# Two attention layers with routed experts: one sequence of ten periods in place of phases per layer

## The chip, the core and the metric

The kernel runs on one core of one Trainium2 chip. The core has five engines: TensorE (PE, with its weight loads shown as PEld), VectorE (DVE), ScalarE (ACT), GpSimd (POOL) and SyncE (SP), which issues most of the transfers. Each engine runs its own list of instructions in order, and the lists meet through semaphores. The metric is the time of one execution on the device in microseconds; the profile adds one execution with every instruction's start and length.

## What is computed

The input is x with 4 batches of 512 tokens of 128 numbers. Two layers follow one another, each with a norm, an attention s and a routed feed-forward g, joined as `x + s * silu(g)`:

```python
xn = _layernorm(x)
s = _L0_attn_ref(xn, ...)        # 16 heads of 8, window of 64 back, 4 value heads
g = _silu(_L0_ffn_ref(xn, ...))  # 8 experts, gelu, the larger index of the top 2
x = x + s * g
xn = _layernorm(x)
s = _L1_attn_ref(xn, ...)        # a second layernorm, windows of 64 that overlap, residual, MLP 128-512-128
g = _silu(_L1_ffn_ref(xn, ...))  # 8 experts, relu, argmax
x = x + s * g
```

In layer 0 q and k are normalised per head; the scores of a token, halved, go through a sigmoid whose mean over the row gives a fitness, and the fitness of all rows, normalised per head, scales the scores ahead of the softmax. So a batch needs two passes over its scores: one for the fitness, one for the weights. In layer 1 the row maxima of the first pass are the shift of the second. The attention of layer 1 ends in an MLP with its own norm and a residual.

## The kernel before

All data of the two layers stays on the chip; only the rows sorted by expert go through device memory. The program is a row of phases, and in each of them every engine has a piece of code of its own, one behind the other in its list: loads, norm (`norm_phase(0)`), routing (`route_phase(0)`), `attention0`, gather and join, the same with 1, `mlp_phase`, last join. Norm and MLP are hardware loops of two turns, with two batches in a turn: `turns` lets each engine drain and report at the end of a turn, and `clear_when_met` on SP waits for all four and clears the semaphores. All constants are loaded by some 40 transfers at the start, and every engine waits for all of them (`loaded`, `LOADS_ALL`).

Routing sorts the 2048 tokens by expert into 24 tiles of 128 rows: VectorE picks the expert and counts (L1439 to L1483, with serial additions over 16 tiles and 8 experts), GpSimd scatters the rows with 16 indirect transfers (L1495). The 24 tiles are 12 groups of two: SP loads the two experts' weights (L448) and the sorted rows (L449), TensorE turns the rows (L461) and multiplies them up (L467), VectorE adds the bias (L501), ScalarE applies Gelu or Relu (L487), TensorE multiplies down (L476), ScalarE copies the result (L493), GpSimd adds the second bias (L509), and SP stores it (L454). After the last group GpSimd gathers the rows back (L1506).

An attention phase runs over periods b = -1 to 4 of 11 steps k. In period b the scores of batch b are made in steps 0 to 7 ("p1": `scores`, and `tanh` and `reduce` in layer 0, `reduce` in layer 1), while batch b-1 has its logits, exponentials and values in steps 3 to 10 ("p2": `logits`, `exp`, `weigh`), and the projections of batch b+1 are made. Steps 7 to 10 of layer 0 also turn the sums of batch b into its fitness (`inverse`, `fitness`, `turned_fitness`, `fit_q`). q, k, and the scaled q are split by VectorE into three bf16 parts, and SP copies the parts into place with 12 transfers each (`pack`, L431). The end of a period is written out behind step 10: the last values, the last turning back and the projections that follow it. The groups of experts stand at fixed steps, in `GROUP_AT`: five in period 0, three each in periods 1 and 2, one in period 3:

```python
        GROUP_AT = {(0, 0): 0, (0, 2): 1, (0, 4): 2, (0, 6): 3, (0, 8): 4, (1, 2): 5, (1, 5): 6, (1, 8): 7,
                    (2, 2): 8, (2, 5): 9, (2, 8): 10, (3, 2): 11}
```

PSUM is used as two slots for scores (`SLOT`), and four single banks: EX and ED for the experts, CT for values and turning back, M for all else. `Bank.take` lets TensorE wait until the reader of a bank's last content is done.

## Time and profile before

| | |
|---|---|
| median of 3 runs | 908.61 us (907.57 to 910.1) |
| profiled execution | 911.61 us, its span 909.8 us |
| TensorE busy, with granted clock | 552.6 us (61%), 0.708 |
| VectorE, ScalarE, GpSimd busy | 355.0, 260.8, 101.7 us |
| transfers | 63.82 MB, 70 GB/s over the span |
| chain that ended last | PE 44%, DVE 13%, issue 13%, SP's queue 10%, ACT 8%, DMA 6% |

The span runs from the first to the last instruction of the execution. A busy TensorE is a time in which at least one matmul was under way, with ends that are modelled. The granted clock is the share of TensorE's full clock, in the mean of a stretch. The chain of work that ended last is followed back from the last instruction, at each step to what released it.

### The profile page before, as it was taken

To read this page: it belongs to the slowest core of one execution; us is meant where nothing else is said; L and a number is where in the kernel's file an instruction comes from. 1 tells how busy PE (TensorE), PEld (TensorE's weight loads), DVE (VectorE), ACT (ScalarE), POOL (GpSimd) and SP (SyncE) were. 2 spreads that over 40 slices of the span, in tenths; PEclk is the share of its full clock that TensorE was granted. 3 is DMA by queue.
4 is the path that set the end of the run, shared out by engine and by line. 5 is a ranking of instruction groups with operands and counts; after the bars stand their busy time and mean duration, and the time that the engine had idled before them with its cause. 6 is when DMAs were issued, how large, how long until landed. Compare 5 with 4: busy or idle time off the path is not lost.

```text
span 909.8 us, 16721 instructions
## 1 busy us (share of the span) xinstructions
PE 552.6 (61%) x7002; PEld 403.7 (44%) x7002; DVE 355.0 (39%) x791; ACT 260.8 (29%) x360; POOL 101.7 (11%) x113
## 2 busy tenths in 40 slices
PE   0263077475777678836364235778887888882644
PEld 0252056354545455413363024666655665561323
DVE  0227137447454645511655404263252233011342
ACT  0112035125454545304210002134232233231322
POOL 1113300000000000060110600000000000015000
PEclk9997578678696886557655558589777765555768
DMA  7100643643632521040000375655237000001001
GB/s 221 48 0 21 116 160 99 162 100 90 111 93 52 106 73 27 1 83 1 1 0 1 81 151 114 149 154 171 74 52 162 16 8 3 11 8 40 1 0 46
DMA packets 53006, 63.82 MB, mean 70 GB/s; under 512 B 11210, under 2 KB 44282, under 8 KB 52922
## 3 DMA queue, kind: packets, MB, share of 16 engines
q1 hardware_dynamic: 50472, 57.04, 27.3%
q0 software_dynamic: 2464, 5.77, 2.3%
q8 instruction: 54, 0.88, 0.4%
q14 instruction: 16, 0.13, 0.1%
HBM read 38.60 MB, written 8.26 MB: 52 GB/s over the span
## 4 chain that ended last, share of the span: by engine, by line
PE 44%; DVE 13%; issue 13%; SPq 10%; ACT 8%; DMA 6%; POOL 3%; another core or an unknown queue 2%; POOLq 0%; DVEq 0%; ACTq 0%
SPq L431 6%; PE ps_turn L467 6%; PE ps_turn L476 4%; DMA xg<-sorted_x 3%; PE ps_proj L1107 2%; PE ps_score L1092 2%; PE ps_score L1404 2%; PE ps_proj L679 2%; PE ps_proj L352 2%; PE ps_score L1066 2%; PE ps_proj L355 2%; POOL moe L1506 2%; PE ps_proj L1410 2%; SPq L204 2%
## 5 line engine op out<-in xcount | busy, mean ns | idle before, releaser
L467 PE MATMUL ps_turn<-xgT,wblock 128*128 128x128 f32 x384 | 74.8, 374 | 17.4 <-ACT xgT L484 17.4
L467 PEld LDWEIGHTS ps_turn<-xgT,wblock 128*128 128x128 f32 x384 | 69.1, 279 | 25.4 <-ACT xgT L484 25.4
L509 POOL TENSOR_TENSOR ys<-ys,wblock 128x256 f32<-128x256 f32 x24 | 17.4, 724 | 466.9 <-ACT ys L493 466.9
L1237 DVE TENSOR_REDUCE gm<-ps_score 128x16 f32<-128x1024 f32 x32 | 39.0, 1223 | 75.6 <-PE ps_score L1066 75.6
L476 PE MATMUL ps_turn<-wblock,hT 128*128 128x128 f32 x384 | 58.9, 316 | 14.3 <-ACT hT L487 14.2
L830 DVE TENSOR_REDUCE gm<-ps_score 128x8 f32<-128x1024 f32 x32 | 39.1, 1223 | 71.0 <-ACT pT L752 70.8
L476 PEld LDWEIGHTS ps_turn<-wblock,hT 128*128 128x128 f32 x384 | 54.4, 226 | 19.5 <-ACT hT L487 18.0
L501 DVE TENSOR_TENSOR hT<-ps_turn,wblock 128x512 f32<-128x512 f32 x48 | 32.8, 690 | 67.5 <-PE ps_turn L467 67.4
L487 ACT ACTIVATE hT<-hT 128x1024 f32<-128x1024 f32 x24 | 25.4, 1056 | 94.5 <-DVE hT L501 94.5
L346 PE MATMUL ps_turn<-ident,xs 128*128 128x128 f32 x32 | 8.7, 435 | 65.6 <-DVE xs L312 65.6
L760 ACT ACTIVATE pT<-ps_score 128x1024 f32<-128x1024 f32 x32 | 32.7, 1024 | 47.9 <-PE ps_score L666 29.3
L1184 ACT ACTIVATE pT<-ps_score 128x1024 f32<-128x1024 f32 x32 | 32.7, 1022 | 46.2 <-PE ps_score L1092 46.0
L752 ACT ACTIVATE pT<-ps_score 128x1024 f32<-128x1024 f32 x32 | 32.6, 1020 | 40.8 <-PE ps_score L627 40.4
L1506 POOL DMA_INDIRECT moe<-sorted_y,pos x32 | 30.3, 946 | 107.3 <-PE ps_score L1092 67.3
L833 DVE TENSOR_REDUCE tsum<-pT 128x8 f32<-128x1024 f32 x32 | 38.7, 1208 | 0.0
L1495 POOL DMA_INDIRECT sorted_x<-xn,pos x32 | 31.6, 987 | 54.6 <-DVE pos L1483 45.5
L346 PEld LDWEIGHTS ps_turn<-ident,xs 128*128 128x128 f32 x32 | 5.7, 217 | 67.7 <-DVE xs L312 67.7
L1107 PE MATMUL ps_proj<-pT,v 128*18 128x64 f32 x1024 | 28.9, 271 | 1.3 <-DVE xsT L1258 0.5
L679 PE MATMUL ps_proj<-pT,v 128*32 128x256 f32 x256 | 26.5, 495 | 1.3 <-ACT pT L760 0.9
L1264 DVE TENSOR_TENSOR s_out<-ps_proj,shared 128x128 f32<-128x128 f32 x16 | 4.7, 292 | 57.5 <-PE ps_proj L1124 57.5
L1114 PE MATMUL ps_proj<-ident,osb 128*128 128x128 f32 x64 | 15.4, 387 | 18.2 <-ACT osb L1191 11.4
L1254 DVE RECIPROCAL wtot<-ps_proj 128x32 f32<-128x32 f32 x16 | 5.7, 358 | 53.1 <-PE ps_proj L1114 53.1
(282 smaller groups left out, 1082.3 us busy)
## 6 DMA issues: line engine op xcount, KB each, us to landing
wblock<-in_L_we SPq DMA_DIRECT2D x48, 578.0 KB, 4.7
qT<-xs SPq DMA_DIRECT2D x48, 64.0 KB
kT<-xl SPq DMA_DIRECT2D x48, 64.0 KB
xg<-sorted_x SPq DMA_DIRECT2D x24, 128.0 KB, 5.7
sorted_y<-ys SPq DMA_DIRECT2D x24, 128.0 KB, 3.0
xlT<-xn SPq DMA_DIRECT2D x48, 64.0 KB
eq<-xs SPq DMA_DIRECT2D x36, 64.0 KB
sorted_x<-moe POOLq DMA_DIRECT2D x2, 768.0 KB, 7.7
```

Of the source, the lines that this page charges most:

```text
L431: sp.dma_start(dst[r:r + HD, :, :], parts[64 * par:64 * par + 64, s, :]).then_inc(loaded, 16)
L467: ins = te.matmul(bank[:, c * P:(c + 1) * P], w1[:, 2 * (g % 2) + n, c * P:(c + 1) * P], xgT[:, n, :], start=True, stop=True)
L476: ins = te.matmul(EX[:, n * P:(n + 1) * P], hT[:, n, c * P:(c + 1) * P], w2[:, 2 * (g % 2) + n, c * D:(c + 1) * D], start=(c == 0), stop=( ...
L501: nc.vector.tensor_tensor(hT[:, n, :].rearrange("p (c k) -> p c k", c=FC), bank.rearrange("p (c k) -> p c k", c=FC), b1s[:, 2 * (g % 2) + ...
L679: ins = te.matmul(o, v0[b % 2][:, u, 32 * g:32 * g + 32], pT[:, n % 2, par * 512 + hf * 256:par * 512 + hf * 256 + 256], start=True, stop= ...
L760: nc.scalar.activation(pT[:, n % 2, :], SLOT[slot], ACT.Exp).then_inc(s_p, 1)
L830: nc.vector.tensor_reduce(gmx[b % 2][:, t, :].rearrange("p (a r) -> p a r", a=2)[:, :, 4 * hf:4 * hf + 4], SLOT[PLACE["p1", b, n] % 2].rea ...
L833: nc.vector.tensor_reduce(tsum[:, t, :].rearrange("p (a r) -> p a r", a=2)[:, :, 4 * hf:4 * hf + 4], th[:, n % 2, :].rearrange("p (a j k) ...
L1107: ins = te.matmul(o, v[:, b % 2, m, 18 * h:18 * h + 18], pT[:, n % 2, 64 * h:64 * h + 64], start=True, stop=True)
L1184: nc.scalar.activation(pT[:, n % 2, :], SLOT[PLACE["p2", b, m] % 2], ACT.Exp).then_inc(s_p, 1)
L1237: nc.vector.tensor_reduce(gm[:, b % 2, :].rearrange("p (a m r) -> p a m r", a=2, m=NU)[:, :, m, :], SLOT[PLACE["p1", b, m] % 2].rearrange( ...
L1506: po.indirect_dma_start(out=moe[:, t * D:(t + 1) * D], out_offset=None, in_=sorted_y, in_offset=bass.IndirectOffsetOnAxis(ap=pos[:, t:t + ...
```

## The change

Both layers now stand in one sequence. After a prologue (norm of the four batches, first projections and packs), each engine runs `for p in PERIODS: for k in range(STEPS)`, ten periods of 11 steps. Layer 0's p1 of batch b is in period b+1, its p2 in period b+2; layer 1's are four periods later, so that period 5 holds layer 0's last p2 and layer 1's first p1. The tables at the top place the rest: the 24 groups of experts at every other step (`GROUP_AT`: two in period 1, six in 2, four in 3, five each in 7 and 8, two in 9), the joins of layer 0 with the second norm per batch (`JOIN_AT`), layer 1's projections (`PROJECT_AT`), its routing (`ROUTE_AT`), the MLP per batch (periods 7 to 10, steps 3 to 9) and the last joins (`LAST_JOIN`). Hardware loops and the meetings of all engines are gone. The end of a period (turning back, head, projection) is moved to the first steps of the next. A group is loaded two steps ahead of its use, stored two steps behind.

The constants are five blocks with a semaphore each (`BLOBS`), and x comes batch by batch; gate biases are added by VectorE and not by matmuls. The k parts of batch 0 are packed by GpSimd. Layer 1's own norm is folded: its scale goes into the weights and its shift into biases at the start, and one scaling of x by the product of both norms' roots (`xraw`) is turned for gates, q, k and v. Silu is written with tanh. Prefix sums in routing are made by doubling (`running`).

```diff
+BLOBS = {
+    "first": (("ident", P), ("L0_wqk", 2 * P), ("sel", 64), ("L0_gw", NE), ("L0_bqk", 2), ("L0_rms", 2)),
+    "second": (("iota8", NTT * NE), ("cnst", P + NTT + NXT), ("L0_gb", NE), ("L0_wv", 32), ("L0_bv", 32),
+               ("L0_wo", D), ("L0_bo", D), ("tab", 12)),
+    "third": (("L1_wqk", 2 * P), ("L1_wv", D), ("L1_wo", D), ("L1_bo", D), ("L1_gw", NE), ("L1_gb", NE), ("L1_eb", NE),
+              ("L1_mw1", DF), ("L1_mw2", DF), ("L1_mb2", D), ("L1_bqk", 2), ("L1_bv", 1), ("L1_mb1", FC), ("L1_ln", 4)),
+    "masks": (("identb", P), ("maskq", 1024), ("maskt", 3 * P), ("eye64", 512), ("eyeb", P)),
+    "edges": (("shl", 3 * P), ("edge", 1024)),
+}
...
+PERIODS = range(1, 11)
+STEPS = 11
...
+GROUP_AT = [at(1, 7), at(1, 9), at(2, 0), at(2, 2), at(2, 4), at(2, 6), at(2, 8), at(2, 10), at(3, 1), at(3, 3), at(3, 5), at(3, 7),
+            at(7, 2), at(7, 4), at(7, 6), at(7, 8), at(7, 10), at(8, 1), at(8, 3), at(8, 5), at(8, 7), at(8, 9), at(9, 0), at(9, 2)]
+GROUP = {s: g for g, s in enumerate(GROUP_AT)}
+FIRST_LOADS = {at(1, 6): 0, at(7, 0): 1}
+JOIN_AT = [at(4, 2), at(4, 8), at(5, 4), at(6, 2)]
+JOIN = {s: c for c, s in enumerate(JOIN_AT)}
+PROJECT_AT = [at(4, 5), at(5, 1), at(6, 0), at(7, 0)]
+ROUTE_AT = at(6, 6)
+LAST_JOIN = {at(10, 0): 0, at(10, 1): 1, at(10, 2): 2, at(10, 10): 3}
...
-        def turns(eng, name, n):
-
-
-            with eng.Fori(0, n) as i:
-                yield i
-                eng.drain().then_inc(arrived, 1)
-                eng.wait_ge(go[name], 1)
-                eng.sem_clear(go[name])
-
-        def clear_when_met(sp, first, last):
-
-            sp.wait_ge(arrived, 4)
-            sp.sem_clear(range(first.num, last.num + 1))
-            sp.sem_clear(arrived)
-            for e in go.values():
-                sp.sem_inc(e, 1)
...
+            def gates(L, c):
+                te.wait_ge(n_xT, B * L + c + 1)
+                if L == 1 and c == 0:
+                    exb.take(te, n_gate, 2)
+                for t in range(NT):
+                    o = (CT, EX)[L][:, (c * NT + t) * NE:(c * NT + t + 1) * NE]
+                    ins = te.matmul(o, (xnT, xrT)[L][:, (c * NT + t) * P:(c * NT + t + 1) * P], W[f"L{L}_gw"], start=True, stop=True)
+                ins.then_inc(n_gp, 1)
...
+            for p in PERIODS:
+                b0, b1, c = p - 1, p - 5, p - 7
+                for k in range(STEPS):
+                    s, u = at(p, k), k - 3
+                    if s in GROUP:
+                        ex.pe_turn(te, GROUP[s], edb)
+                    if 0 <= b0 - 1 < B and u >= 0:
+                        logits0(b0 - 1, u)
+                        if u in (3, 5, 7):
+                            turn_back(f, b0 - 1, u // 2 - 1)
+                    if 0 <= b1 - 1 < B and u >= 0:
+                        logits1(b1 - 1, u)
+                        if u in (3, 5, 7):
+                            turn_back(g1, b1 - 1, u // 2 - 1)
+                    if 0 <= b0 < B and k < NU:
+                        scores0(b0, k)
+                    if 0 <= b1 < B and k < NU:
+                        scores1(b1, k)
+                    if k == 0:
+                        if 0 <= b0 - 2 < B:
+                            turn_back(f, b0 - 2, 3)
+                        if 0 <= b1 - 2 < B:
+                            turn_back(g1, b1 - 2, 3)
+                    if 0 <= b0 - 1 < B and u in (4, 6):
+                        project_out(f, 0, b0 - 1, u // 2 - 2)
+                    if 0 <= b0 - 2 < B and k < 2:
+                        project_out(f, 0, b0 - 2, 2 + k)
...
-                    if b >= 1:
-                        weigh(b - 1, NU - 1)
-                        turn_back(b - 1, NT - 1)
-                        project_out(b - 1, NT - 1)
...
+                    if s in GROUP:
+                        ex.pe_up(te, GROUP[s], exb, edb)
...
+                    if 0 <= c < B:
+                        if k == 5:
+                            mlp_turn(c)
+                        if k in (6, 7):
+                            mlp_up(c, k - 6)
+                        if k == 9:
+                            mlp_down(c)
...
+            def running(a_, b_, n, view):
+
+                src, dst, lag = a_, b_, 1
+                while lag < n:
+                    st.beside(nc.vector.tensor_copy(view(dst, 0, lag), view(src, 0, lag)))
+                    st(nc.vector.tensor_tensor(view(dst, lag, n), view(src, lag, n), view(src, 0, n - lag), ALU.add))
+                    src, dst, lag = dst, src, 2 * lag
+                return src
...
+                    for n in range(B):
+                        if s == JOIN_AT[n]:
+                            join(0, n)
+                            norm_stats(1, n)
+                        if s == JOIN_AT[n] + 1:
+                            normalise_x(1, n)
+                        if s - PROJECT_AT[n] in (1, 2):
+                            split_in(n, s - PROJECT_AT[n] - 1)
+                    if s == ROUTE_AT:
+                        keep_gates(1)
+                        pick_expert(1)
+                    if s == ROUTE_AT + 1:
+                        got = tile_experts(1)
+                    if s == ROUTE_AT + 2:
+                        positions(got)
...
+            pack(po, K0[0], kh, K_TERMS, f.kpart, 0, f.kld0)
...
+                    if s - 1 in GROUP:
+                        ex.pool_bias(po, GROUP[s - 1])
+                    if s - 1 == GROUP_AT[NG - 1]:
+                        gather(0)
+                    if s in JOIN:
+                        root_norm(1, JOIN[s])
+                        residual(JOIN[s])
...
+                    if s - 1 == GROUP_AT[2 * NG - 1]:
+                        gather(1)
+                    if 0 <= c < B and k == 3:
+                        mlp_root(c)
+                        mlp_bias(c)
...
+            load_x(0)
+            load_blob("first")
+            load_x(1)
+            load_x(2)
+            load_x(3)
+            sp.dma_start(rsel, a["rsel"]).then_inc(spread_in, 16)
+            sp.dma_start(fsel, a["fsel"]).then_inc(spread_in, 16)
+            load_blob("second")
+            load_blob("masks")
...
+            pack0(0, 0)
+            load_blob("third")
+            load_blob("edges")
...
+                    if 1 <= b0 + 1 < B and k in (4, 5):
+                        pack0(b0 + 1, k - 4)
+                    for n in range(B):
+                        if s - PROJECT_AT[n] in (1, 2):
+                            pack1(n, s - PROJECT_AT[n] - 1)
...
+                    if s in FIRST_LOADS:
+                        L = FIRST_LOADS[s]
+                        sp.wait_ge(r_exp, L + 1)
+                        sp.wait_ge(r_sorted, 16 * NTT * (L + 1))
+                        ex.load(sp, NG * L)
+                        ex.load(sp, NG * L + 1)
+                    if s - 2 in GROUP:
+                        g = GROUP[s - 2]
+                        ex.store(sp, g)
+                        if g % NG + 2 < NG:
+                            ex.load(sp, g + 2)
+                    if 0 <= b0 < B and k == 10:
+                        pack_fit(b0)
```

SP's list, before at the first packs of batch 1 (period 0, steps 4 and 5) in layer 0, where groups 2 and 3 stand loaded ahead of them:

```order
L448 DMA wblock<-in_L_we 128x1156
L449 DMA xg<-sorted_x 128x2x128
L431 DMA eq<-xs 8x8x512 x12
L431 DMA ek<-xl 8x8x512 x12
L454 DMA sorted_y<-ys 128x2x128
```

SP's list now, from the packs of batch 0 through those of batch 1 (period 1, steps 4 and 5) to the first expert's weights:

```order
L298 DMA qT<-xs 8x8x512 x12
L1547 DMA third<-in_third 128x1827
L1547 DMA edges<-in_edges 128x1408
L298 DMA eq<-xs 8x8x512 x12
L298 DMA ek<-xl 8x8x512 x12
L325 TENSOR_LOAD expert
L325 ISA x2
L326 ISA
L326 DMA wblock<-in_L_we 128x1156
```

The packs of batch 1 now stand ahead of the first load of an expert, where four groups were loaded before them.

TensorE's list, before at the end of period 1 of layer 0: values (L679), turning back (L686), head (L692), projection (L694) and the next period's first scores (L613):

```order
L644 MATMUL ps_proj<-shared,moe 128x128 x4
L679 MATMUL ps_proj<-pT,v 32x4x64 x4
L692 MATMUL ps_proj<-ident,head 128x128
L694 MATMUL ps_proj<-L_wo,headT 128x128
L679 MATMUL ps_proj<-pT,v 32x4x64 x4
L686 MATMUL ps_proj<-ident,osb 128x128 x4
L692 MATMUL ps_proj<-ident,head 128x128
L694 MATMUL ps_proj<-L_wo,headT 128x128
L613 MATMUL ps_score<-maskq,identb 128x512 x2
```

TensorE's list now, in step 0 of a period of layer 0: the last of its scores (L553), then turning back, projection and head of the batch that ended in the period before, and the scores of step 1 (L539):

```order
L551 MATMUL ps_score<-kT,eq 64x64
L553 MATMUL ps_score<-kT,eq 64x128 x8
L616 MATMUL ps_proj<-first,ctxT 128x128 x4
L634 MATMUL ps_proj<-second,headT 128x128
L622 MATMUL ps_proj<-first,head 128x128
L539 MATMUL ps_score<-masks 128x512 x2
```

Turning back, head and projection moved from ahead of the next batch's scores to among them.

GpSimd's list, before at the end of layer 1: scatter, second biases of the experts, gather, the end of a loop's head, and the MLP's root:

```order
L1495 DMA sorted_x<-xn,pos 3072x128 x16
L509 TENSOR_TENSOR ys<-ys,wblock 128x256 x12
L1506 DMA moe<-sorted_y,pos 128x128 x16
L81 UNCONDITIONAL_BRANCH
L1391 TENSOR_TENSOR rstd<-var,neghalf 128x8
```

GpSimd's list now, from period 8 on, with the MLP's root (L1492) and bias (L1497) per batch:

```order
L1492 TENSOR_TENSOR mrstd<-mvar,neghalf 128x4
L1497 TENSOR_TENSOR s_out<-s_out,third 128x512
L391 TENSOR_TENSOR ys<-ys,wblock 128x256 x6
L1466 DMA moe<-sorted_y,pos 128x128 x16
L1492 TENSOR_TENSOR mrstd<-mvar,neghalf 128x4
L1497 TENSOR_TENSOR s_out<-s_out,third 128x512
```

The last gather stands between the MLP's roots of batch 1 and batch 2, where it stood ahead of the whole MLP.

## Rows read from the trace of the kernel before

**Rows 1.** Busy us of each engine, with share of the span and instructions:

```profile
PE 552.6 (61%) x7002; PEld 403.7 (44%) x7002; DVE 355.0 (39%) x791; ACT 260.8 (29%) x360; POOL 101.7 (11%) x113
```

**Rows 2.** Stretches: from:to, length, busy PE, PEld, DVE, ACT, POOL, PEclk, DMA, GB/s:

```profile
0.00:36.00 36.00, 0.00 (x0) 0.00 (x0) 2.46 (x17) 1.28 (x1) 4.79 (x10) 1.00 0.59 170
...
115.70:186.80 71.10, 48.31 (x403) 38.75 (x401) 37.32 (x56) 24.39 (x32) 3.61 (x5) 0.76 0.42 125
186.80:264.50 77.70, 53.47 (x587) 38.05 (x586) 42.50 (x73) 36.17 (x45) 2.17 (x3) 0.79 0.48 107
264.50:339.00 74.50, 52.77 (x590) 36.04 (x588) 40.41 (x68) 37.34 (x46) 2.18 (x3) 0.80 0.36 77
339.00:393.00 54.00, 43.89 (x471) 25.85 (x465) 29.23 (x47) 23.54 (x28) 4.37 (x5) 0.59 0.15 24
393.00:434.00 41.00, 19.52 (x252) 9.52 (x251) 3.14 (x12) 11.36 (x16) 11.50 (x13) 0.67 0.22 36
...
600.90:664.30 63.40, 51.22 (x1075) 39.56 (x1073) 24.72 (x43) 21.86 (x33) 2.90 (x4) 0.82 0.44 129
664.30:732.80 68.50, 54.39 (x1075) 40.64 (x1073) 24.75 (x43) 20.39 (x31) 2.17 (x3) 0.75 0.38 72
...
787.00:829.00 42.00, 30.21 (x616) 21.02 (x616) 4.77 (x15) 11.34 (x15) 10.42 (x11) 0.50 0.07 18
...
835.00:898.00 63.00, 37.30 (x183) 25.72 (x184) 21.64 (x66) 18.57 (x25) 3.37 (x3) 0.74 0.00 1
```

**Rows 3.** The chain that ended last: start us, us, what:

```profile
40.03 1.12 PE ps_turn L346 x4
...
106.20 8.22 DMA kT<-xl
...
135.18 3.79 PE ps_turn L467 x16
...
393.16 18.58 another core or an unknown queue
...
620.89 2.07 PE ps_turn L467 x16
...
654.17 1.03 PE ps_proj L1107 x32
...
664.98 2.02 PE ps_proj L1026 x2
```

**Rows 4.** VectorE in order of time, first and last step of the routing:

```profile
67.22 0.29 DVE L1439 TENSOR_REDUCE best<-gate 128x16 f32<-128x128 f32 x1 [10.07 <-SPq L91]
...
81.02 0.17 DVE L1483 CAST pos<-posf 128x16 int32<-128x16 f32 x1
```

**Rows 5.** SP's queue in order of time, first packs of q:

```profile
90.52 7.98 SPq L431 DMA_DIRECT2D qT<-xs  x12
```

**Rows 6.** Groups by line and shape: busy us, mean ns of one, idle before, releaser:

```profile
L467 PE MATMUL ps_turn<-xgT,wblock 128*128 128x128 f32 x384 | 74.8, 374 | 17.4 <-ACT xgT L484 17.4
L476 PE MATMUL ps_turn<-wblock,hT 128*128 128x128 f32 x384 | 58.9, 316 | 14.3 <-ACT hT L487 14.2
...
L501 DVE TENSOR_TENSOR hT<-ps_turn,wblock 128x512 f32<-128x512 f32 x48 | 32.8, 690 | 67.5 <-PE ps_turn L467 67.4
...
L1495 POOL DMA_INDIRECT sorted_x<-xn,pos x32 | 31.6, 987 | 54.6 <-DVE pos L1483 45.5 <-issue 9.2
...
L487 ACT ACTIVATE hT<-hT 128x1024 f32<-128x1024 f32 x24 | 25.4, 1056 | 94.5 <-DVE hT L501 94.5
...
L461 PE MATMUL ps_turn<-ident,xg 128*128 128x128 f32 x48 | 13.4, 375 | 15.6 <-DMA xg<-sorted_x 15.6
...
L487 ACT ACT_TABLE_LOAD x8 | 10.3, 1283 | 0.1
```

**Rows 7.** TensorE in order of time, end of period 1 of layer 0:

```profile
257.47 0.64 PE L679 MATMUL ps_proj<-pT,v 128*32 128x256 f32 x8
...
263.31 1.06 PE L613 MATMUL ps_score<-maskq,identb 128*128 128x512 bf16 x2
```

More of the change, by code:

```diff
@@ new lines, in block_kernel, with pack @@
+        back = [sem(f"back{b}") for b in range(B)]
+        j_e = sem("j_tanh")
+        j_x = sem("j_joined")
+        stored = sem("stored")
+        def pack(eng, dst, parts, terms, done, n, loaded):
+            for s in range(3):
+                eng.wait_ge(done, n + s + 1)
+                for m, part in enumerate(terms):
+                    if part == s:
+                        for par in range(2):
+                            r = 64 * par + HD * m
+                            eng.dma_start(dst[r:r + HD, :, :], parts[64 * par:64 * par + 64, s, :]).then_inc(loaded, 16)
@@ L433, in block_kernel @@
[L433 to L442 removed]
+        Q_TERMS, K_TERMS = (0, 0, 0, 1, 1, 2), (0, 1, 2, 0, 1, 0)
@@ L1484, in vec @@
[L1484 to L1493 removed]
+                nc.vector.tensor_copy(pos[:, :], posf[:, :]).then_inc(r_pos, 1)
```

2420 lines of the change are left out of this document (1175 added, 1245 removed).

## The prediction

> **What bounds the kernel now.** I read the busy shares first, then the stretches of the program, then the chain of work that ended last, and last the waits inside the attention periods. TensorE is busy 552.6 us, 61% of the span, and no other engine reaches 40% [rows 1]: no engine is the bound. The stretches [rows 2] show two kinds of loss. Some 300 us hold no attention period: the start up to the first score at 115.7, the second norm with its routing, the MLP (63 us) and the last join. In them the work is one batch-wide step after another, each waiting for all of the one before. The ten attention stretches are five of layer 0 (71.1, 77.7, 74.5, 54.0, 41.0) and five of layer 1 (63.4, 68.5 and 42.0 are shown). TensorE is busy 69% of the 77.7 and 81% of the 63.4: these are bound by the round trips between engines that each run a list in order, not by a sum of work. So a period's length is its count of steps times a round trip, and the fill and the drain of each layer (a period with scores alone, one with values alone) cost nearly as much as a full one.
>
> **The change part by part.** The periods of after are worked out from the stretches of before, so the sum is a start, S, and P1 to P10.
>
> *Start.* Before, nothing starts until every load has landed at 33 us (the first stretch of [rows 2]), although batch 0 needs only its quarter of x and the block "first", 0.5 of the 6.1 MB that this stretch moves. At its 170 GB/s that is 3 us; with launch and issue, 6. From 33 to the first issue of a pack at 90.5 [rows 5] before are 57 us; 8 of them lead to batch 0 turned (41.2, [rows 3]), and the 26 from there to the routing's first step and the 14 of the routing [rows 4] leave the chain. The projection and squares that lay under the routing come back on it, less the clearing of v: 4 by estimate. That leaves 21, so the first part of q is ready at 27. The 24 packs then took from 90.5 to the landing at 114.4 [rows 3, 5]. K's twelve now go out on GpSimd, beside SP's twelve for q. I take 23: S = 50. Bounds: 43 if two queues halve the time, 60 if GpSimd's slower issue counts in full (1.3 us with its gap in the scatter, [rows 6], where SP takes 0.66).
>
> The rule that speaks against this part: the Trainium skill (Trainium Kernel Development and Optimization, Key Constraints) says that transfers issued from SP, ACT and GpSimd share the same 16 DMA engines, and that issuing from several saves issue time alone. By that S lies at the 50 taken and not at 43; the 8.2 us from the last issue to its landing [rows 3] agrees with a backlog behind the queue.
>
> *One expert group* costs TensorE (74.8 + 58.9) / 24 = 5.6 us; on the chain it is two biases of 0.69, the Gelu of 1.06 and a table load of 1.28 there and back, 5.0 [rows 6]. I take 5.5 in layer 0. In layer 1 Relu needs no table: 2.4 on the chain, 5.6 on TensorE; I take 4. *The tail* of a period (last values, turning back, projections, each a round trip) is 5.8 us in layer 0 [rows 7] and 11 in layer 1 [rows 3]. It is now spread over the first steps of the next period, where logits wait for packs anyway (18.6 us in the 41.0 stretch, [rows 3]); without that cover the 6 and 11 come back, since the next projection waits for the same bank of PSUM.
>
> *P1* = 71.1, less three of its five groups (16.5), plus the routing in VectorE's list. That was 14 us [rows 4]; sums that double in four and three rounds replace 15 and 7 serial additions: 11. New on the path: SP issues batch 1's q and k packs ahead of the first expert loads, so these leave some 10 us after batch 1's k is split and need some 10 more to land; step 7 wants them 6 us after the split. That is 14; before, all 24 groups together cost 15.6 us of such idle time [rows 6], so the ends are 1 and 20. P1 = 79.6. *P2* = 77.7 + 11 (three groups more, one of them under the pack wait) − 6 + 12: two loads, for steps 2 and 6, stand behind packs, as a group is now loaded two steps ahead. P2 = 94.7. *P3* = 74.5 + 5.5 − 6 + 9 (one such load) = 83. *P4* = 54 − 6 + 14: two joins with their norms, 5.5 of VectorE each (eight passes like the bias, [rows 6]), and part of two splits. P4 = 62. *P5*, the drain of layer 0 and the fill of layer 1 in one: 41 − 6 + 18 (five reductions 7.5, a join 5.5, splits 5) = 53. *P6* = 63.4 − 12 (three groups) − 11 + 5.5 + 9 (routing with one pick) = 55. *P7* = 66 (mean of 63.4 and 68.5) + 8 − 11 + 10 + 14 = 87: the 10 is a batch of the MLP, a quarter of its 37.3 us of TensorE [rows 2], and the 14 comes of the scatter, which takes 20 us (16 by 1.3), and a load of 10, while only four steps of 4 us lie between. *P8* = 66 + 8 − 11 + 10 = 73.
>
> *P9* = 42 − 11 + 8 + 10 = 49, and one wait that is new. In GpSimd's list the last gather, sixteen issues like the scatter's, now stands ahead of the MLP's square root for batch 2. VectorE waits for that root at step 4, and blending stands behind it on VectorE, so TensorE stops too. Store 3, gather 20, root 2, less two steps of 3: 19. P9 = 68. Bounds: 0, if the store is early, to 26. *P10* = a tail of 11 and one batch of the MLP alone (of the 63 us for four, norm, matmuls and the join, about 23 as no second batch covers its waits): 34.
>
> Sum: 50 + 79.6 + 94.7 + 83 + 62 + 53 + 55 + 87 + 73 + 68 + 34 = 739.3 us of span. The profiled execution was 911.6 with a span of 909.8, so 741.1; it stands 0.33% over the median 908.6, and on the median's scale the sum is 739.
>
> The blocks of constants and the gates' biases moved to VectorE cost nothing that is late: the start covers them, and without it they cost one pass of 0.3. The folded second norm takes four transposes, a scaling and a bias pass per batch away; it is in the 5.5 of a join.
>
> **Rivals.** *Denser work keeps TensorE at full clock.* The granted clock is 0.75 to 0.82 in full periods and 0.50 in the last drain [rows 2], a mix of its levels 1.2 and 2.4 GHz, and low after idle stretches. At the full one the up matmuls of a group take 2.07 us where the slow ones take 3.79 [rows 3]; with half of 24 groups twice a group, and 64 value steps, that is some 50 us, and with half of the 35 us of late loads gone, 739 − 50 − 19 = 670. For it: the idle stretches go. Against it: inside the periods, where the groups lie, the round trips remain. The Trainium skill (TensorE: Matmul & The Clock Gate, Part 1) says that activity releases the throttle and idling brings it back; by it P6, P9 and P10, with few matmuls a step, would stay slow. That neither adds to nor takes from the terms above.
>
> *Steps lock.* Two more strands, joins and MLP, share one bank of PSUM and one list per engine. If in four of five of the 110 steps the next user waits one VectorE pass of 0.69 us [rows 6] longer than in the stretches that I took over, that is 61 us: 800. For it: the tail's projections now stand among the next batch's. Against it: the steps that wait for packs hide them.
>
> *Slower than before.* SP is a single list in which packs, shifts, expert loads and stores wait for one another. If every expert load stands behind packs, as three do in my sum, each of 24 groups adds a 10 us load: 739 + 240 − 35 = 944. It decides once the stall per group is above (908.6 − 739) / 24 = 7 us over the forecast's. Against it: the groups of layer 1 have no packs near them but in P7, and before the stall was 0.65 us a group. That the layers do not overlap at all is close to this and as unlikely: layer 1's batches need only their own joined batch up to the second routing.
>
> **How the numbers follow.** Forecast 739: 0.60. Full clock, about 670: 0.18. Locked steps, about 800: 0.17. Slower, about 944: 0.04. Within 0.3%, about what a measurement of this kernel can tell from no change: 0.01. The forecast's own bounds (S −7 to +10, late loads −30 to +25, gather −19 to +7) are some 700 to 775 if they do not all fall one way. The range 675 to 805 takes these in and reaches to the neighbours; about half of the full-clock case and the slower one lie outside, under 0.2. Faster 0.95, same 0.01, slower 0.04.
>
> **What would show it.** First score near 50 us; from one period's first score to the next the P above. P1: TensorE idle for some 14 us ahead of step 7, released by the load of sorted rows. P9: VectorE idle for some 20 us, released by the root on GpSimd, with sixteen gathers ahead of it. A granted clock above 0.85 over the span would speak for the second case, many short waits for one PSUM bank for the third. What would most easily make it wrong are the late loads: they come from the order of a queue, and little like them is in the trace.

## The result

The changed kernel takes 826.11 us (median of 10 runs, 821.53 to 830.72) where the kernel before takes 910.74 in the same runs: a ratio of 0.906, with a 95% interval of 0.902 to 0.910. Runs more than 1.5% above the fastest of their kernel, at a lower granted clock, are left out of this ratio and of those below. Forecast were 739 us, between 675 and 805. The sign was right, the size was not: 85 us came instead of 170.

The profiled execution took 816.6 us, with a span of 813.6. The line of its page with the busy times answers to [rows 1]:

```profile
PE 505.6 (62%) x6904; PEld 365.2 (45%) x6904; DVE 330.5 (41%) x760; ACT 259.2 (32%) x349; POOL 125.6 (15%) x142
```

TensorE is busy 47 us less, but its share has hardly risen: the span fell by 96 us and the idle time by half of that. The granted clock is 0.707 in the mean, 0.708 before. The stretches below answer to [rows 2]: periods 1 to 8 from first score to first score, and 9 (columns: from:to and length in us, then busy us and instructions of each engine, granted clock, share of the transfer engines, GB/s).

```profile
47.40:145.60 98.20, 43.01 (x315) 30.88 (x316) 46.60 (x109) 18.33 (x22) 20.33 (x21) 0.57 0.32 70
145.60:236.50 90.90, 61.34 (x656) 45.59 (x654) 41.77 (x69) 41.94 (x52) 3.62 (x5) 0.79 0.44 115
236.50:343.50 107.00, 66.45 (x634) 48.62 (x630) 40.73 (x70) 40.78 (x52) 6.18 (x8) 0.71 0.35 74
343.50:422.30 78.80, 40.74 (x471) 22.90 (x469) 47.37 (x107) 23.45 (x31) 21.29 (x21) 0.63 0.31 46
422.30:470.10 47.80, 37.76 (x623) 22.93 (x622) 24.31 (x58) 16.20 (x24) 3.08 (x3) 0.68 0.38 52
470.10:546.90 76.80, 48.28 (x976) 32.21 (x974) 33.20 (x99) 16.62 (x24) 21.07 (x21) 0.57 0.23 42
546.90:626.10 79.20, 68.45 (x1171) 52.45 (x1169) 29.52 (x61) 31.61 (x46) 5.19 (x6) 0.79 0.45 122
626.10:700.50 74.40, 63.84 (x1199) 53.28 (x1197) 25.02 (x53) 30.48 (x46) 6.14 (x8) 0.91 0.37 108
700.50:778.00 77.50, 44.23 (x736) 33.39 (x734) 10.76 (x34) 23.42 (x32) 19.53 (x21) 0.71 0.13 37
```

Beside the forecast, and beside two later runs that are explained below (us; P8 to P10 together):

| | S | P1 | P2 | P3 | P4 | P5 | P6 | P7 | P8 to P10 | span |
|---|---|---|---|---|---|---|---|---|---|---|
| forecast | 50 | 79.6 | 94.7 | 83 | 62 | 53 | 55 | 87 | 175 | 739.3 |
| measured | 47.4 | 98.2 | 90.9 | 107.0 | 78.8 | 47.8 | 76.8 | 79.2 | 187.5 | 813.6 |
| e11, no indirect transfers, early loads | 49.2 | 77.6 | 89.2 | 96.1 | 64.1 | 49.9 | 58.6 | 82.5 | 165.8 | 733.1 |
| e13, the best version | 47.2 | 81.3 | 89.1 | 86.1 | 66.4 | 49.1 | 74.5 | 78.4 | 170.5 | 742.6 |

Four periods are some 20 us too long each: 1, 3, 4 and 6. Of TensorE's waits the largest are these (engine, line and tile, what it waited for: us in total, times, longest):

```profile
PE ps_turn L340 <- DMA xg<-sorted_x: 60.8, 7, 24.5
PE ps_proj L750 <- DVE sqq L1342: 32.8, 2, 24.2
PE ps_proj L622 <- DVE s_out L1263: 19.4, 2, 19.3
```

The first are the late loads of the forecast, the second the wait for the root in period 9. The third is new: nothing in the forecast makes VectorE 19 us late at the start of period 4. VectorE there waited for ScalarE's first tanh, and this for TensorE's scores. By the trace the scores had run by 344.6 and all of TensorE's other work by 348.0, but the tanh was released only at 363.5. "remote" means that the profile finds no instruction that ended when the wait did. GpSimd issued the 16 indirect transfers of layer 0's gather from 340.3 to 360.1. In order of time, the last scores, TensorE's last work, the last of the gather, and the tanh:

```profile
344.32 0.28 PE L553 MATMUL ps_score<-kT,eq 48*64 48x128 bf16 x4
347.32 0.64 PE L634 MATMUL ps_proj<-second,headT 128*128 128x128 f32 x2
359.17 0.94 POOL L1466 DMA_INDIRECT moe<-sorted_y,pos  x1 [0.30 <-issue]
363.49 1.02 ACT L907 ACTIVATE pT<-ps_score 128x1024 f32<-128x1024 f32 x1 [16.72 <-remote]
```

(The expectations of e1 and e3 below take this for scores that last 20 us; what came 19 us late is the word that they were done.) In period 6 TensorE's own work is held up, in order of time: GpSimd's scatter (POOL), TensorE's logits (L724, two steps of them) and the exponential that waits for them.

```profile
517.08 0.64 PE L724 MATMUL ps_score<-qT,ek 48*64 48x64 bf16 x32
517.81 1.07 POOL L1460 DMA_INDIRECT sorted_x<-xn,pos  x1 [23.35 <-DVE pos L1153]
519.90 0.88 PE L724 MATMUL ps_score<-qT,ek 48*64 48x64 bf16 x20
521.25 0.42 PE L724 MATMUL ps_score<-qT,ek 48*64 48x64 bf16 x5 [0.47 <-issue]
...
537.03 0.97 POOL L1460 DMA_INDIRECT sorted_x<-xn,pos  x1 [0.30 <-issue]
540.46 0.27 PE L724 MATMUL ps_score<-qT,ek 48*32 48x32 bf16 x7 [0.51 <-issue]
540.79 1.02 ACT L916 ACTIVATE pT<-ps_score 128x1024 f32<-128x1024 f32 x1 [18.16 <-PE ps_score L724]
```

At 517 a step of 32 logits takes 0.64 us. From 519.9 the 80 of a last step come in handfuls, some 0.7 us or a multiple of it apart, until 540.7, and what ends the gaps is "issue": no semaphore. GpSimd's 16 indirect transfers run from 517.8 to 538.0. The theory: a run of indirect transfers of GpSimd holds up what TensorE issues and what it reports. "Crawl" stands for both from here on. The rivals: any transfer that GpSimd issues does it; the traffic of those rows does it, whoever issues; it has nothing to do with GpSimd.

This stood in the trace of before, in a place that the prediction read for something else. Its first gather ran from 388 to 408 under the start of the drain of layer 0, and one step of logits there, TensorE alone, in order of time (L656 are the masks of the step before):

```profile
405.00 0.61 PE L656 MATMUL ps_score<-eye,maskt 64*128 64x512 bf16 x2 [10.74 <-DMA xlT<-xn]
406.52 0.36 PE L666 MATMUL ps_score<-xlT,kT 51*128 51x64 bf16 x5
408.08 0.21 PE L666 MATMUL ps_score<-xlT,kT 51*128 51x64 bf16 x1 [1.20 <-issue]
...
410.18 0.21 PE L666 MATMUL ps_score<-xlT,kT 51*128 51x64 bf16 x1 [1.19 <-issue]
411.58 0.40 PE L666 MATMUL ps_score<-xlT,kT 51*128 51x64 bf16 x8 [1.19 <-issue]
414.26 0.63 PE L666 MATMUL ps_score<-xlT,kT 51*128 51x64 bf16 x16
```

Sixteen matmuls take 5.5 us, and 0.63 in the next step. The forecast took all of the 18.6 us there [rows 3] for a wait for packs; 10.7 of them are one, and the crawl of 5.5 follows.

### The profile page after: what moved, and what is told of

Read it like the earlier page. It is cut to its first block, busy times and chain, and to the rows that moved or that the text cites. A ratio compares the mean times of both kernels' runs of the same rounds, so it can differ in the third digit from the quotient of the medians.

```text
span 813.6 us, 16306 instructions
## 1 busy us (share of the span) xinstructions
PE 505.6 (62%) x6904; PEld 365.2 (45%) x6904; DVE 330.5 (41%) x760; ACT 259.2 (32%) x349; POOL 125.6 (15%) x142
## 3 DMA queue, kind: packets, MB, share of 16 engines
q0 software_dynamic: 3040, 6.56, 3.2%
## 4 chain that ended last, share of the span: by engine, by line
PE 34%; DVE 19%; issue 18%; ACT 7%; SPq 7%; DMA 7%; another core or an unknown queue 4%; POOL 3%; ACTq 0%; POOLq 0%; DVEq 0%
SPq L298 5%; DMA xg<-sorted_x 5%; PE ps_turn L357 4%; PE ps_turn L348 3%; DVE tsum L1201 3%; PE ps_proj L616 2%; ACT pT L907 2%; PE ps_proj L741 2%; PE ps_score L696 2%; POOL moe L1466 2%; PE ps_score L724 2%; DMA qT<-xs 2%; DVE gm L1198 2%; DVE xn L384 2%
## 5 line engine op out<-in xcount | busy, mean ns | idle before, releaser
L357 PE MATMUL ps_turn<-wblock,xn 128*128 128x128 f32 x384 | 60.2, 321 | 6.1 <-ACT xn L370 6.1
L348 PE MATMUL ps_turn<-xgT,wblock 128*128 128x128 f32 x384 | 62.1, 329 | 0.5 <-ACT xgT L365 0.5
L348 PEld LDWEIGHTS ps_turn<-xgT,wblock 128*128 128x128 f32 x384 | 58.8, 241 | 4.4 <-issue 2.9
L357 PEld LDWEIGHTS ps_turn<-wblock,xn 128*128 128x128 f32 x384 | 56.0, 231 | 10.5 <-ACT xn L370 9.0
L370 ACT ACTIVATE xn<-xn 128x1024 f32<-128x1024 f32 x24 | 25.4, 1057 | 87.3 <-DVE xn L384 87.3
L340 PE MATMUL ps_turn<-first,xg 128*128 128x128 f32 x48 | 11.8, 334 | 60.8 <-DMA xg<-sorted_x 60.8
L616 PE MATMUL ps_proj<-first,ctxT 128*128 128x128 f32 x128 | 25.9, 335 | 19.2 <-ACT ctxT L925 19.2
L384 DVE TENSOR_TENSOR xn<-ps_turn,wblock 128x512 f32<-128x512 f32 x48 | 31.9, 684 | 14.4 <-PE ps_turn L348 14.0
L925 ACT ACTIVATE ctxT<-ps_proj 128x512 f32<-128x512 f32 x32 | 19.1, 596 | 36.4 <-PE ps_proj L741 18.8
L934 ACT ACTIVATE headT<-ps_proj 128x128 f32<-128x128 f32 x32 | 8.8, 274 | 63.8 <-PE ps_proj L630 36.2
```

The costliest lines, as they stand in the source:

```text
L348: ins = te.matmul(bank[:, c * P:(c + 1) * P], w1[:, 2 * (g % 2) + n, c * P:(c + 1) * P], xgT[:, n, :], start=True, stop=True)
L357: ins = te.matmul(EX[:, n * P:(n + 1) * P], hT[:, n, c * P:(c + 1) * P], w2[:, 2 * (g % 2) + n, c * D:(c + 1) * D], start=(c == 0), stop=( ...
L384: nc.vector.tensor_tensor(hT[:, n, :].rearrange("p (c k) -> p c k", c=FC), bank.rearrange("p (c k) -> p c k", c=FC), b1s[:, 2 * (g % 2) + ...
L616: ins = te.transpose(CT[:, j * P:(j + 1) * P], ctxT[:, j * P:(j + 1) * P], ident)
```

## The experiments

Each run was timed beside the kernel before, and its ratio is to that; 0.01 is 9 us. The changed kernel itself, beside the same runs as e5 to e7, is the base line:

> The changed kernel as it is, on the chip and beside the runs of the kernel before that the next three are compared with: a ratio of 0.900 to 0.910.

It gave 0.902 (0.897 to 0.907), with a span of 817.0.

**e2: the gather of layer 0 with plain transfers, by GpSimd.**

```diff
+                    if L == 0:
+                        po.dma_start(moe[:, t * D:(t + 1) * D], sorted_y[t * P:(t + 1) * P, :]).then_inc(back[t // NT], 16)
+                        continue
                     po.indirect_dma_start(out=moe[:, t * D:(t + 1) * D], out_offset=None, in_=sorted_y,
```

> The 16 indirect transfers of layer 0's gather become 16 plain ones of the same size, still issued by GpSimd at the same place; the rows are in the wrong order, nothing else changes. If any transfer that GpSimd issues slows TensorE, the 17 us in which the first tanh of period 4 waits (346 to 363) stay. If it is the indirection, they go: the span falls by 10 to 17 us, to about 800. If neither has to do with it (a code load or traffic), they stay as well.

0.880 (0.875 to 0.885); period 4 takes 63.3 us instead of 78.8. In order of time, GpSimd's sixteen transfers and the first tanh of period 4:

```profile
335.92 8.74 POOL L1467 DMA_DIRECT2D moe<-sorted_y  x16 [2.12 <-DMA sorted_y<-ys]
340.77 1.02 ACT L907 ACTIVATE pT<-ps_score 128x1024 f32<-128x1024 f32 x1 [0.42 <-PE ps_score L553]
```

The tanh waits 0.4 us, not 16.7, although GpSimd is still issuing. So it is not any transfer that GpSimd issues, and not a code load. Nor is it the amount: GpSimd's queue (q0 of the page) moves 3040 packets with 6.56 MB in both kernels. The order of the rows in device memory changed with the indirection, and the two were not tried apart.

**e3 and e4: the gather of layer 0, and the scatter of layer 1, with plain transfers by SP.** The edit of e4 (that of e3 is alike, behind the packs of the fitness):

```diff
-                    if s == ROUTE_AT + 2:
-                        scatter(1)
...
+                    if s == ROUTE_AT + 2:
+                        sp.wait_ge(n_xn, 2 * NTT)
+                        sp.wait_ge(r_pos, 2)
+                        for t in range(NTT):
+                            sp.dma_start(sorted_x[t * P:(t + 1) * P, :], xn[:, t * D:(t + 1) * D]).then_inc(r_sorted1, 16)
```

> Layer 0's gather becomes 16 plain transfers issued by SP behind the packs of the fitness (rows in the wrong order). If work on GpSimd slows TensorE, the first scores of period 4 end within 3 us of their start instead of 20, though SP's list is 10 us longer there and the first join may wait for it: span 800 to 808. If the traffic of these rows slows TensorE whoever issues it, the scores still crawl while SP issues, for some 10 us.

> Layer 1's scatter becomes 16 plain transfers issued by SP (rows not sorted by expert). If the indirect issues on GpSimd slow TensorE, the logits that took from 519.4 to 540.7 take 3, and the span falls by 15 to 21 us, to some 795. If the slowness comes from the traffic or from code, it stays at 813.

e3: 0.886 (0.882 to 0.890), period 4 64.9 us. e4: 0.880 (0.877 to 0.884), period 6 59.1 us instead of 76.8. In e4 SP issues while TensorE works, in order of time:

```profile
519.18 8.60 SPq L1623 DMA_DIRECT2D sorted_x<-xn  x16
...
522.00 3.05 PE L724 MATMUL ps_score<-qT,ek 48*64 48x64 bf16 x80
```

The same 80 matmuls take 3.05 us. The Trainium skill (SBUF — State Buffer, Who interferes with whom) has transfers and engines on separate ports of SBUF, so that they do not slow one another. For these bytes that holds here, in e2 to e4: as plain transfers they do not slow TensorE. The indirect transfers of GpSimd do.

**e7: the scatter of layer 0 with plain transfers** (in `scatter`, as e2 does in `gather`).

> Layer 0's scatter becomes 16 plain transfers issued by GpSimd (rows not sorted by expert). The scores of steps 4 and 5 of period 1 then end 2 us after their start instead of 7 and 10, batch 1's q and k are split some 12 us earlier and the first rows land as much earlier: 10 to 15 us, ratio about 0.893. If the late loads have nothing to do with the scatter, TensorE just waits longer ahead of step 7 and nothing is gained.

0.901 (0.897 to 0.906): nothing gained. The scores of steps 4 and 5 are quick again, but TensorE then waits 27.1 us for the first rows instead of 24.5, and period 1 takes 93.8 us, where it takes 95.4 to 98.4 in the kernels of e0 to e6 that leave it as it is. The expectation of 12 was wrong: SP's queue, not the scatter, sets when the rows land (e5 shows the other side).

**e6: the gather of layer 0 spread over period 4.**

```diff
                     if s - 1 == GROUP_AT[NG - 1]:
-                        gather(0)
+                        gather(0, 0, 2)
+                    if p == 4 and k < 7:
+                        po.wait_ge(f.sc1, 24 + k)
+                        gather(0, 2 * k + 2, 2 * k + 4)
```

> Layer 0's gather is issued two transfers per step over steps 0 to 6 of period 4, each pair behind the scores of the step before. If an indirect issue costs TensorE a fixed time wherever it lies, the 17 us come back in pieces and the time stays. If it holds up only what TensorE has to fetch next, and each pair falls partly into a wait that is there anyway, half or more goes: 8 to 15 us, ratio 0.89 to 0.897.

0.889 (0.885 to 0.894), period 4 69.6 us: 9 of the 15.5 us that e2 gains there, with the indirect transfers kept. That a short crawl falls partly into waits that are there anyway, as was expected, would fit, but is not shown.

**e1: the last gather behind the root** (in GpSimd's loop, `gather(1)` goes below `mlp_bias(c)`).

> The last gather of GpSimd moves behind the root and bias of the MLP's batch 2 at step (9,3). If only the order in GpSimd's list made TensorE idle from 718 to 743, those 24 us go and the span falls to some 790. If TensorE itself crawls while GpSimd issues a run of indirect transfers, as the scores of 519 to 541 and 343 to 363 suggest (80 matmuls in 21 us, and 36 in 20, where 80 take 3 elsewhere), the scores and values of steps 3 to 8 stretch under the gather instead and most of the gain is given back: 800 to 812.

0.890 (0.885 to 0.895), against 0.902 and 0.906 of the changed kernel; the stretch from period 8 to the end falls by 7.7 us, to 179.8. First the changed kernel, in order of time, the last of the gather's 16 issues, which began at 720.5, the root, and what waited for it:

```profile
739.34 0.94 POOL L1466 DMA_INDIRECT moe<-sorted_y,pos  x1 [0.30 <-issue]
740.29 1.06 POOL L1492 TENSOR_TENSOR mrstd<-mvar,neghalf 128x4 f32<-128x4 f32 x1
741.39 1.11 DVE L1342 TENSOR_SCALAR sqq<-s_out,mmv,mrstd 128x128 f32<-128x128 f32 x4 [26.83 <-POOL mrstd L1492]
742.56 1.12 PE L750 MATMUL ps_proj<-first,sqq 128*128 128x128 f32 x4 [24.24 <-DVE sqq L1342]
```

Then e1, where the gather starts at 725.3:

```profile
726.28 1.88 PE L759 MATMUL ps_score<-sqk,third 128*128 128x512 f32 x4
732.34 0.25 PE L724 MATMUL ps_score<-qT,ek 48*64 48x64 bf16 x4 [0.86 <-issue]
...
747.98 0.26 PE L724 MATMUL ps_score<-qT,ek 48*64 48x64 bf16 x2 [0.51 <-issue]
```

The wait of 24 us is gone, and one step of 32 logits, 0.45 us where TensorE is not held up (725.33), now takes from 731 to 748. The crawl has followed the gather to another place and other work, and gives most of the gain back.

**e5: the loads ahead of the packs on SP.** The block of stores and loads moves to the top of a step, and the first two groups are loaded in two parts:

```diff
+                    if s - 2 in GROUP:
+                        g = GROUP[s - 2]
+                        ex.store(sp, g)
+                        if g % NG + 2 < NG:
+                            ex.load(sp, g + 2)
+                    if s == at(1, 4):
+                        sp.wait_ge(r_exp, 1)
+                        ex.load_weights(sp, 0)
+                        ex.load_weights(sp, 1)
+                    if s == at(1, 5):
+                        sp.wait_ge(r_sorted, 16 * NTT)
+                        ex.load_rows(sp, 0)
+                        ex.load_rows(sp, 1)
                     if 1 <= b0 + 1 < B and k in (4, 5):
                         pack0(b0 + 1, k - 4)
```

> SP issues the first two groups' weights ahead of batch 1's packs and their rows between its q and k packs, and each later load ahead of the packs of its step. If the queue order on SP is what makes TensorE wait for the rows (23 us ahead of step 7 of period 1, 12 each in periods 2 and 3), about 15, 8 and 9 of these go: some 30 us, ratio about 0.875. If the loads are late for another reason (the scatter ends late, or the group before leaves its buffer late), under 10.

0.870 (0.865 to 0.875), 29 us: period 1 loses 16.5, period 2 3.8, period 3 10.4. The order on SP is the cause of most of the late loads: of the 27.9 and 21.4 us that TensorE waits for rows in periods 1 and 2, 11.0 and 15.2 are left, and of 12.5 in period 3 2.8. In the changed kernel, in order of time, the start of the split of batch 1's k, the pack, the loads and the first turn:

```profile
102.14 0.43 DVE L302 CAST xl<-k 128x512 bf16<-128x512 f32 x1
102.64 7.83 SPq L298 DMA_DIRECT2D ek<-xl  x12
111.93 1.49 SPq L326 DMA_DIRECT2D wblock<-in_L_we  x2
113.47 0.43 SPq L327 DMA_DIRECT2D xg<-sorted_x  x1
123.08 0.69 PE L340 MATMUL ps_turn<-first,xg 128*128 128x128 f32 x2 [24.53 <-DMA xg<-sorted_x]
```

**e9: the bias of a group ahead of the split** (in steps 4 and 5 of VectorE's loop, `ex.vec_bias` goes above `mean_square`).

> In steps 4 and 5 VectorE adds the bias of a group ahead of normalising and splitting the next batch's q and k, not behind it. If the 6.4 us in which TensorE waits at 295 to 302 in period 3 are the group's hidden rows held up in VectorE's list, they go and a part of the wait at step (2,4) too: 5 to 8 us, ratio about 0.895. If the split is what is late next (the packs start later and with them the loads behind them on SP), nothing is gained.

It took 820.4 and 821.8 us, against 818.9 to 826.4 of e0: no gain that can be told from noise, and 5 us are not ruled out. The wait at 295 is gone and period 3 is shorter by 3.4. Period 2 is longer by 5, but no more than in e4 (95.1 us), which leaves that period as it is.

**e10 and e11: no indirect transfer at all**; e11 with the loads of e5 and the order of e1 as well (the edits of e2 and e7, for both layers).

> Both scatters and both gathers become plain transfers issued by GpSimd in the same places (rows not sorted by expert and not put back in order). If the indirect issues are what stretched periods 4 and 6, the sum of the single runs holds: 12 to 16 us for layer 0's gather, some 20 for layer 1's scatter, next to nothing for layer 0's scatter, and about 11 for the last gather, which is issued in 9 us instead of 20 ahead of the MLP's root: some 45, ratio about 0.85. If they hide one another's cost, less than 30.

> The same plain transfers, with the loads ahead of the packs on SP and the last gather behind the MLP's root. Here neither indirect issues nor the late loads nor the wait for the root are left, so what remains is the rest of the sum: without its 35 us of late loads and the 19 of the root it gives 686 of span, ratio about 0.755. If the periods themselves were sized too small (steps that lock, a lower clock), it lies above: 0.80 or more.

e10: 0.854 (0.848 to 0.860), 43 to 47 us below the changed kernel, as the sum of the single runs has it. e11: 0.804 (0.799 to 0.809), 734 us: not the 0.755 expected. So besides the crawl, the loads and the root, the rest of the sum is some 47 us short, and by the table above period 3 holds 22 of them (96.1, where the forecast without its late load has 74).

**e12 and e8: all of the reference, with what had helped.** e8 has the loads of e5, the spread gather of e6, and the last gather behind the root, two transfers a step over period 9; e12 has the bias of e9 as well.

> All of the reference is computed: loads ahead of packs, bias first in steps 4 and 5, layer 0's gather spread over period 4 and the last gather over period 9 behind the root, two transfers a step. If the single gains add up (29, 5, 12, and 12 to 20 for the last gather), 58 to 66 us and a ratio of 0.83 to 0.84. If spreading the last gather gives its cost back to the logits, as when it stood whole behind the root, about 0.85.

> The best version so far without the earlier bias, which gained nothing by itself: loads ahead of packs, both gathers spread, the last one behind the root. The ratio stays at 0.84 to 0.85; it is the base of the next two.

e12: 0.843 (0.835 to 0.850). e8: 0.839 (0.833 to 0.845).

**e13: the outputs of the batch before ahead of the sums**, on e8.

```diff
                         blend(b1 - 2, 3)
+                    if 0 <= b0 - 2 < B and k < 2:
+                        keep_out0(b0 - 2, 2 + k)
+                    if 0 <= b1 - 2 < B and k < 3:
+                        keep_out1(b1 - 2, 1 + k)
                     if 0 <= b0 < B and k < NU:
                         reduce0(b0, k)
```

> On that base VectorE takes the last projections of the batch before out of PSUM ahead of the sums of a step, not behind them (steps 0 to 2 of a period). In the trace of the base the next batch's projections (two in period 3, at 226 and 239) wait for this copy, which waits for two sums of 1.2 us each. If the tail of a period is not hidden in the first steps but stands in their round trips, 2 to 2.5 us go in each of steps 0 and 1 of periods 2 and 3, and some 1 us in the later ones: 5 to 12 us, ratio about 0.833. If the waits for packs hide the tail, as the forecast had it, nothing changes.

0.817 (0.812 to 0.823): 20 us less than e8, more than was expected, and the fastest kernel that computes all of the reference (744 us). Period 3 falls from 97.1 to 86.1. Periods 4 to 7 fall by 2 to 3 us each, which is no more than they differ by among kernels that leave them as they are. Step 0 of period 3 in order of time, VectorE's two sums (L1205, L1208), its copy of the last projection but one (L1270), and the next batch's projection (L501) that waits for the copy, first in e8:

```profile
220.74 1.22 DVE L1205 TENSOR_REDUCE gm<-ps_score 128x8 f32<-128x1024 f32 x1
221.87 1.21 DVE L1208 TENSOR_REDUCE tsum<-pT 128x8 f32<-128x1024 f32 x1
222.99 0.28 DVE L1270 TENSOR_TENSOR s_out<-ps_proj,second 128x128 f32<-128x128 f32 x1
223.33 2.08 PE L501 MATMUL ps_proj<-xnT,first 128*128 128x512 f32 x2 [2.91 <-DVE s_out L1270]
```

and in e13:

```profile
221.62 0.28 DVE L1270 TENSOR_TENSOR s_out<-ps_proj,second 128x128 f32<-128x128 f32 x1
221.95 2.08 PE L501 MATMUL ps_proj<-xnT,first 128*128 128x512 f32 x2 [0.65 <-DVE s_out L1270]
```

The two waits of L501 for the copy in period 3 fall from 6.2 us to 1.0 together. That is half of the 11. The other half is TensorE's busy time in that period, 66.3 us in e8 and 59.7 in e13 for the same matmuls: the granted clock there is 0.74 in e8 and 0.80 in e13. e16 below, with the same move, has 0.80 again. That the shorter waits brought the higher clock is likely, but not shown.

**e14 and e15: groups with a quarter of their matmuls**, on e8 and on e13.

```diff
-                    for c in range(FC):
+                    for c in range(1 if 8 <= g < 12 else FC):
```

> On the same base the four groups of period 3 multiply only one of their four blocks up and down (their rows come out wrong): about 4 of the 5.6 us of TensorE per group go, and every wait between engines stays. If a group costs the period its TensorE time, as the forecast took it (5.5 each), period 3 loses some 16 us, ratio about 0.825. If the round trips between the engines set the steps, it loses under 6.

> On the version with outputs first, the four groups of period 3 multiply one of their four blocks up and down (their rows come out wrong). That takes some 4 us of TensorE from each, 16 us in all, and leaves every wait between engines. If a group costs the period its TensorE time, period 3 falls from 86 to about 70 and the ratio from 0.817 to about 0.80. If the lists of the engines set the steps, it falls by less than 6 and the ratio to 0.811 at the lowest.

e14: 0.832 (0.823 to 0.841), where e8 has 0.839. e15: 0.818 (0.813 to 0.824), where e13 has 0.817. A gain of 16 us would be 0.018, and e15 rules that out. But the two expectations assume that the rest of TensorE's work keeps its speed, and it did not: over the span the granted clock of the runs compared is 0.704 to 0.714 in e15, where e13 has 0.724 to 0.734. In the profiled executions (753 us in e15, 744 in e13) period 3 and the values of attention in it, first in e13:

```profile
217.60:303.70 86.10, 59.69 (x633) 44.84 (x629) 40.63 (x70) 40.63 (x52) 6.14 (x8) 0.80 0.40 92
L616 PE MATMUL ps_proj<-pT,v 128*32 128x256 f32 x68 | 6.3, 442 | 0.6 <-DVE head L1263 0.6
```

and in e15:

```profile
219.80:308.30 88.50, 56.30 (x538) 35.62 (x535) 41.21 (x71) 40.66 (x52) 7.45 (x9) 0.68 0.40 91
L616 PE MATMUL ps_proj<-pT,v 128*32 128x256 f32 x68 | 8.6, 590 | 1.3 <-issue 0.8 <-DVE head L1263 0.4
```

The groups' matmuls up and down (L355, L364) take 11.5 us there instead of 25.5, but TensorE's busy time falls by 3.4 us only, as the clock is 0.68 instead of 0.80 and the same 68 values take 590 ns each instead of 442. So the time of a group's matmuls did not leave the period; whether it would have shortened it at an unchanged clock is not shown.

**e16: the first two projections ahead of the sums as well** (`keep_out0(b0 - 1, ...)` too goes above `reduce0`), on e13.

> On the same version VectorE also takes the first two projections of a batch (steps 7 and 9) out of PSUM ahead of the sums of the step. If the copies behind sums hold TensorE up there as in steps 0 and 1, up to 2.3 us go in step 7 of each of the four periods of layer 0 that have one: 5 to 9 us, ratio about 0.81. If the next user of that bank comes later anyway, nothing changes.

0.824 (0.819 to 0.829), not below e13: no gain. By the expectation's second case, the next user of that bank comes later anyway.

## Why the prediction was wrong, step by step

**The start** held: the first score is at 47.4 us, forecast 50, bounds 43 to 60. It is two misses that nearly cancel: the first part of q was ready at 23.1, not 27, and the packs took 24.3, not 23. SP and GpSimd had issued all packs by 33.2, and the last landed some 14 us later, so here a second queue saved issue time and not the time of the transfers; 1.6 MB of constants, which SP issues at 31.1 and 31.7, shared those 14 us.

**The price of the scatter and the gather failed.** The forecast priced them on GpSimd alone (20 us, 16 by 1.3) and put them beside attention at no cost to TensorE. In their place the runs showed the crawl: they cost 15.5 us of period 4 (e2) and 17.7 of period 6 (e4). These two are most of why P4 and P6 came out 17 and 22 us too long: without them they take 63.3 and 59.1, where 62 and 55 were forecast. No rival and no bound had this term, and so the range's end at 805 was too low.

**The cover of the tail failed.** The forecast put the tail under logits that wait for packs anyway. The term was −6 in P2 to P5 and −11 in P6 to P9, with the price named "without that cover". Of the cover read from the trace, 18.6 us, 10.7 were a wait for packs. In steps 0 and 1 the next batch's projections wait for the bank that the tail leaves last, and the copy that frees it stood behind two sums. e13 takes away no part of the tail, only this wait, and gains 20 us, 11 of them in period 3, of which 5 are the wait and 6 the higher clock. That is the mechanism of the rival "steps lock", one bank and one list per engine, but in the first steps of a period, with 2.9 and 3.3 us in period 3 instead of 0.69 everywhere.

**The terms of 5.5 and 4 for an expert group** are not confirmed. e14 and e15 take most of a group's matmuls away and show no gain, but the clock fell with them. What a group costs its period was not measured.

**The late loads** were right in place and cause. For P2 and P3 the terms were 12 and 9; e5 takes 3.8 and 10.4 away. For P1 14 was forecast and 24.5 came. The mis-sized part is that step 7 wants the rows 6 us after the split of k: TensorE was there at 98.6, the split began at 102.1. From the split to the loads and from these to the rows 10 us each had been forecast, and 10 and 11 came.

**P7** was 8 us shorter than forecast: the scatter and the load were priced there at 14, but the scatter ended at 538.0, ahead of the period, and TensorE waits 1.3 us for rows in it. **P9** was right in cause and place: TensorE waits 24.2 us for the root on GpSimd, forecast 19, bounds 0 to 26. That it would be cheap to mend was not claimed; e1 shows that it is not, since the crawl takes its place.

**The rivals.** A TensorE at full clock did not come: 0.707 over the span; only period 8 has 0.91. (Half of its 35 us of late loads is 17.5, not 19, so its sum is 671.5.) A lower clock in single periods was no rival, and came: period 3 was taken from a stretch of 74.5 us with TensorE busy for 52.8 at 0.80 [rows 2]; with one group more, 5.6, that is 58.4, and it was 66.4 at 0.71, so some 8 us by estimate are the clock. Nor do [rows 2] show a clock that is low after idle stretches alone: it is 0.59 in the 54.0 us where TensorE is busy 81% of the time, and 1.00 in the 36 us without a matmul. Slower than before did not come either.

**The sum.** Periods 1, 3, 4, 6 and 8 to 10 are 93.7 us over the forecast, the others 19.4 under it. Of the 93.7 the runs show some 33 as crawl (e2, e4), 11 in period 3 as tail with the clock that came with it (e13), and 15 as the sizes of the first loads and of the root. The other 34 are not settled. Period 3 still takes 86 us in e13 where 74 was forecast without its late load. Further copies (e16) do not explain it, and what the matmuls of its groups have to do with it stays open (e15).

## What to carry to other kernels

Work that is moved beside other work must be read for what it does to engines that it shares no semaphore with. Look in the old trace for a place where the two already overlap, and for rows whose gaps end in "issue" or "remote". A copy that empties a bank belongs ahead of the long passes in its engine's list where the next user already waits for it (e13; where none waits it gained nothing, e16), and a small reorder of that kind, in VectorE's list or in SP's (e5), can be worth as much as a large one. When matmuls are taken away to price them, read the granted clock beside the time (e15). When a wait of 20 us has one cause in a list, ask what the mover of that list will meet in its new place.

## What the runs showed of the hardware

A run of 16 indirect transfers on GpSimd, 1.27 us apart, cut TensorE to handfuls of small matmuls 0.7 us or a multiple apart: 80 in 21 us where 3.05 is usual. Plain transfers of the same bytes, issued by GpSimd (8.7 us for 16) or by SP (8.6 us), did nothing of the kind. It does not begin at once: in e1 the four wide f32 matmuls and 32 values that came in the first 5 us of the gather went at full speed, and the 32 logits behind them did not. It outlasts the last issue, by 2.5 us in period 6 (538.0 to 540.5) and 3.4 in period 4 (360.1 to 363.5). During the scatter of layer 0 the eight f32 matmuls of L523 took 2.08 us, as they do in e7 without it. It holds up TensorE's reports too: in period 4 ScalarE was released 19 us after the scores had run. What in the chip is shared was not tried. A late supply of instructions to TensorE would fit the gaps of period 6, but not these reports.
